# The attention loop of a two-layer graph network: the order of work on VectorE and TensorE within a step

## The chip, the cores and the metric

One core of a Trainium2 chip runs one program. The metric is device time in microseconds, the median of several runs. One execution was profiled.

## The reference

3125 nodes with 128 features, 53125 directed edges sorted by their target, 32 features per edge. The change touches the first layer, which is attention over edges:

```python
Q, K, V = h @ Wq + bq, h @ Wk + bk, h @ Wv + bv          # 8 heads of 16
scores  = sum(Q[dst] * K[src]) * scale + (edge_attr @ We + be)
exp_s   = exp(scores - segment_max(scores, dst)[dst])
denom   = segment_sum(exp_s, dst) + 1e-10
agg     = segment_sum(exp_s / denom[dst] * V[src], dst)
x       = x + agg @ Wo + bo
```

The second layer (a graph convolution with degree weights) works from the result and from the degrees of the nodes. The change does not touch it, apart from one by-product: how often each node is a source is counted in the attention loop.

## The kernel before, in words

**Groups and steps.** The edges go in 32 groups of 1664: 128 partitions with 13 consecutive edges each (T = 13, tiles t = 0 to 12). The tiles form four chunks: 0-3, 4-7, 8-11 and 12. Because edges are sorted by target, the targets of a group lie in a window of 128 nodes. One step g of the loop treats group g's scores and maxima ("edges") and finishes the sums of group g - 1 ("nodes"). The first and second steps and the last three are written out, the ones between are a hardware loop of two steps. Most tiles have two buffers, by the parity of the group.

**Each engine has its own program**, in order; semaphores tie them together.

- *POOL* (L648 on) gathers rows of kv_tab by source, one indirect DMA per tile (L668). Tile 0 and tile 8 wait until the weighing of group g - 2 has read the buffer, tile 7 waits until the tiles before it in its chunk have landed.
- *SP* loads, per group: attr_s (L526, L528), dloc_b (L519, each edge's target within the window, sent to all partitions), qwin (L534, the window's queries), and xwin (L541). Its loop is `load_edges(k)`, `store_nodes(k - 2)`, `load_nodes(k)`. `store_nodes` (L549) waits for the new rows of its group, which VectorE makes in the step after that group's scores. So `load_edges(k)` comes in the queue behind the wait for new_rows of group k - 3, which VectorE makes in step k - 2.
- *PE*, in step g: `query(g, (2, 3))` (L1554) picks each edge's query row with the one-hots ST; chunk c waits until the product of chunk c - 2 has read its PSUM bank. Then `window_sums(g - 1)` (L1566): 26 matmuls that sum the weighted values per node with the one-hots S, and the carry from the window before (L1572, L1574). Then the counts of sources (L1587), the transposes for the two scans (L1591 to L1602), the transpose of the average (L1597), the output product (L1607, L1608), and the first half of the next group's queries with the bias products (L1534, L1538).
- *DVE*, in step g: `scores` makes four products (L935) with per-head sums (L941), adds the bias (L952), makes the source one-hots (L905), and the front scan of maxima (L957). `combine(g - 1)` takes the carry (L1019 to L1024), makes shift (L868), S for tile 12 (L872) and ST (L880, `row_one_hots`, which waits for dloc_b) for the group g + 1, adds the sums (L1031), runs the scan over partitions (L968), and averages (L1036 to L1041). Then `backward` (L974 to L976), the partition scan back (L987 to L992), `shifted` (L997 to L999), `new_rows` (L1050, L1051), the counts (L912), the carry's factor (L1004), and `weigh` (L1012), which multiplies the values by their weights.
- *ACT* makes S for tiles 0 to 11 (L1378, L1381) once the window sums have released it, copies the average's transpose (L1387), and takes the exponentials (L1391, L1397).

The scans are chained: front scan on DVE, transpose on PE, scan over partitions on DVE, transpose on PE, back scan on DVE, and the same again.

Of the kernel before, what the change touches and what calls it, by code (L numbers as in the profile page):

```python
# [51 lines left out]
TB = CH[2][0]  # L52

# [73 lines left out]
def build(nc, x, src_t, dst_t, dst_before, dst_after, dst_first, dst_run, src_run, attr, wqkv, bqkv, we, be, wo, bo, w1t, b1,  # L127
# [12 lines left out]
    with ExitStack() as ctx:  # L140
# [584 lines left out]
        def _(dve):  # L725
# [200 lines left out]
            def scores(g, b, st, more):  # L926
# [18 lines left out]
                product(0)  # L945
                for c in range(NCH):
                    if c + 1 < NCH:
                        product(c + 1)
                    per_head(c)
# [65 lines left out]
            def combine(g, b, st, edges, more, next_st):  # L1015

# [4 lines left out]
                if more:  # L1021
                    shift_matrix(g + 2, b, s_rc, s_S)
# [4 lines left out]
                if more:  # L1027
                    edge_one_hots(g + 2, b, s_S, TA)
                    row_one_hots(g + 2, b)
                st.sync()  # L1030
                V.tensor_tensor(R[:, b, :], R[:, b, :], ps_r[:, 0:C + 1], ALU.add).then_inc(s_R, 1)  # L1031
                if edges:
                    scan_partitions(g + 1, 1 - b, next_st)
                dve.wait_ge(s_R, g + 1)
                r3 = R[:, b, 0:C].rearrange("p (h e) -> p h e", h=H)
                st.mark(V.tensor_scalar(rden[:].unsqueeze(2), r3[:, :, DH:DH + 1], 1e-10, None, ALU.add))  # L1036
                if edges:
                    first_row(g + 1, next_st)
                st.sync()
# [19 lines left out]
            def step(g, b, edges=True, nodes=True, more=True, far=True):  # L1059

                A = Steps(nc, dve, s_dA, NA * g)
                B = Steps(nc, dve, s_dB, NB * (g - 1))
                if edges:
                    scores(g, b, A, more)
                if nodes:
                    combine(g - 1, 1 - b, B, edges, edges and more, A)
                    B.check(NB)
                else:
                    scan_partitions(g, b, A)
                    first_row(g, A)  # L1070
                    shift_matrix(g + 1, 1 - b, s_rc, s_S)
                    edge_one_hots(g + 1, 1 - b, s_S, TA)
                    row_one_hots(g + 1, 1 - b)
                if edges:
                    backward(g, b, A)
                    if far:
                        set_idx(g + 2, b, s_idx)
                    scan_partitions_back(g, b, A)
                    shifted(g, b, A)
                if nodes:  # L1080
                    new_rows(g - 1, 1 - b)
                if edges:
                    add_counts(g)
                    factor(g)
                    weigh(g, b)
                    A.check(NA)
# [412 lines left out]
        def _(pe):  # L1499
# [58 lines left out]
            def window_sums(g, b, bias_read=True):  # L1558
# [4 lines left out]
                for t in range(T):  # L1563
                    if t == TB:
                        pe.wait_ge(s_wv, 2 * g + 2)
                    mm = M.matmul(ps_r[:, 0:C + 1], S[:, b, t, :], wv[:, t, :], start=(t == 0), stop=(t == T - 1))  # L1566
# [3 lines left out]
                if bias_read:  # L1570
# [5 lines left out]
            def step(g, b, edges=True, nodes=True, more=True):  # L1576
                if edges:
                    query(g, b, (2, 3))
                if nodes:
                    window_sums(g - 1, 1 - b, edges)  # L1580
                if edges:

# [7 lines left out]
                    pe.wait_ge(s_v1, g + 1)  # L1590
                    M.transpose(p_v1, f1[:, :, T - 1], ident[:]).then_inc(s_v1T, 1)  # L1591
                if edges:
                    wait_apart(pe, s_cf, g + 1, (s_part, 1))
                    M.transpose(p_c1, c1[:, b, 0:P], ident[0:H, 0:H]).then_inc(s_cfT, 1)
                if nodes:
                    pe.wait_ge(s_agn, g)
                    M.transpose(ps_f[:, 0:D], agn[:], ident[:]).then_inc(s_agTp, 1)  # L1597
                if edges:
# [3 lines left out]
                    M.transpose(p_c2, c2[:, 1:P + 1], ident[0:H, 0:H]).then_inc(s_cbT, 1)  # L1602
                if nodes:
# [5 lines left out]
                if edges and more:  # L1609
                    query(g + 1, 1 - b, (0,))  # L1610
# [173 lines left out]
```

## Time and profile before

| | us |
|---|---|
| median of 3 runs | 1093.63 (1091.49 to 1094.42) |
| the profiled execution | 1094.45 |
| its span, first to last instruction | 1092.3 |
| busy: PE / DVE / ACT / POOL | 884.8 / 734.0 / 393.6 / 661.5 |
| mean granted clock of TensorE, share of full | 0.753 |

The attention loop runs from about 60 to 738 us. What follows is the second layer. Busy time is an average over both: a full engine is not necessarily the one that sets the time, which the chain of waits shows. The granted clock is a share of 2.4 GHz; 0.50 is 1.2 GHz.

### The profile page before, as it was taken

Reading aid. Unit: us, or ns where it says so; the run is one execution under the profiler, and the core shown is the slowest. Engines: PE = TensorE matmul, PEld = TensorE weight load, DVE = VectorE, ACT = ScalarE, POOL = GpSimd, SP = SyncE. Lnnn points to the kernel's source line nnn. Section 1 sums busy time; section 2 is a strip of 40 time slices with the busy share of each in tenths; the row PEclk is TensorE's granted clock in tenths of the full one; section 3 lists DMA queues with packets and bytes.
Section 4 is the critical chain, followed back from the end, with each engine's and each line's share of the span. In section 5 each row is a group of like instructions: output and inputs, shape, how many; then the busy total and the mean of one; then the engine's idle time right before and its main releaser. Section 6 shows DMA issues by size and latency. Waiting matters only on the chain.

```text
span 1092.3 us, 20358 instructions
## 1 busy us (share of the span) xinstructions
PE 884.8 (81%) x4860; PEld 734.9 (67%) x4860; DVE 734.0 (67%) x2772; ACT 393.6 (36%) x1091; POOL 661.5 (61%) x629
## 2 busy tenths in 40 slices
PE   4548878988888987888998888873599989898994
PEld 2237767877787876777887787762277676676664
DVE  8746576576576666667667657648867767686863
ACT  1532232233233223224224223302745645464640
POOL 0166767776776776776676776600267676667673
PEclk9866766676676676667667667665699999999997
DMA  5553433443443433443443343301212222212221
GB/s 151 166 168 98 130 117 110 141 117 106 142 119 104 142 121 109 118 141 113 119 138 115 110 145 113 114 21 64 80 50 68 59 65 53 67 53 65 58 66 37
DMA packets 87845, 111.18 MB, mean 102 GB/s; under 512 B 20787, under 2 KB 65791, under 8 KB 87807
## 3 DMA queue, kind: packets, MB, share of 16 engines
q0 software_dynamic: 26624, 68.20, 21.5%
q1 hardware_dynamic: 61191, 42.64, 13.4%
q8 instruction: 12, 0.20, 0.1%
q14 instruction: 18, 0.15, 0.0%
HBM read 99.83 MB, written 10.95 MB: 101 GB/s over the span
## 4 chain that ended last, share of the span: by engine, by line
POOL 42%; issue 24%; DMA 15%; DVE 11%; PE 7%; POOLq 1%; DVEq 0%; SPq 0%; ACT 0%
POOL kv L668 26%; POOL kv L703 16%; DMA kv<-kv_tab,idx 9%; DMA kv<-hs_tab,idx 4%; PE ps_r L1566 1%; PE ps_q L1554 1%; DVE ST L880 1%; DMA kv_tab<-qkv 1%; DVE wv L1012 1%; PE ps_q L1516 1%; DVE sc L941 1%; PE ps_f L1608 1%; DVE st L748 1%; PE ps_f L1607 1%; DVE qkv L1267 1%
## 5 line engine op out<-in xcount | busy, mean ns | idle before, releaser
L668 POOL DMA_INDIRECT kv<-kv_tab,idx x416 | 462.1, 1111 | 249.8 <-issue 166.9
L703 POOL DMA_INDIRECT kv<-hs_tab,idx x208 | 199.1, 957 | 166.2 <-DMA hs_tab<-qkv 70.8
L1378 ACT ACTIVATE S<-iota,nloc 128x128 f32<-128x128 f32 x384 | 122.1, 389 | 381.3 <-PE ps_r L1566 380.2
L1554 PE MATMUL ps_q<-qwin,ST 128*128 128x128 f32 x832 | 205.6, 431 | 2.2 <-DVE ST L880 2.2
L935 DVE TENSOR_TENSOR prod<-kv,ps_q 128x512 f32<-128x512 f32 (+1 forms) x128 | 74.6, 583 | 175.0 <-DMA kv<-kv_tab,idx 106.0
L1554 PEld LDWEIGHTS ps_q<-qwin,ST 128*128 128x128 f32 x832 | 186.1, 329 | 3.2 <-issue 2.3
L1566 PE MATMUL ps_r<-wv,S 128*128 128x137 f32 x832 | 140.0, 341 | 1.8 <-DVE wv L1012 1.8
L1566 PEld LDWEIGHTS ps_r<-wv,S 128*128 128x128 f32 x832 | 139.9, 252 | 2.1 <-DVE wv L1012 2.1
L1697 PE MATMUL ps_r<-qkv,xt 128*128 128x128 f32 x800 | 92.0, 275 | 1.4 <-ACT xt L1468 1.4
L1697 PEld LDWEIGHTS ps_r<-qkv,xt 128*128 128x128 f32 x800 | 90.6, 192 | 1.8 <-issue 1.8
L1705 PE MATMUL ps_f<-kv,S 128*128 128x128 f32 x416 | 60.4, 313 | 25.4 <-DMA kv<-hs_tab,idx 25.4
L1457 ACT ACTIVATE S<-iota,nloc 128x128 f32<-128x128 f32 x208 | 67.0, 387 | 38.9 <-PE ps_f L1689 38.9
L1705 PEld LDWEIGHTS ps_f<-kv,S 128*128 128x128 f32 x416 | 57.9, 226 | 30.3 <-issue 18.4
L1538 PEld LDWEIGHTS ps_c<-we,attr_s 128*128 128x128 f32 (+1 forms) x256 | 63.0, 321 | 19.9 <-DMA attr_s<-in_attr 12.1
L1538 PE MATMUL ps_c<-we,attr_s 128*128 128x32 f32 (+1 forms) x256 | 65.8, 378 | 11.9 <-DMA attr_s<-in_attr 11.9
L941 DVE TENSOR_REDUCE sc<-prod 128x32 f32<-128x512 f32 (+1 forms) x128 | 71.5, 580 | 0.0
L1012 DVE TENSOR_TENSOR wv<-kv,wv 128x1024 f32<-128x1024 f32 x64 | 62.1, 1006 | 0.2 <-ACT wv L1397 0.2
L1381 ACT ACTIVATE S<-S 128x512 f32<-128x512 f32 x96 | 60.5, 630 | 3.0
L1587 PE MATMUL ps_f<-oh_lo,oh_hi 128*50 128x64 bf16 x416 | 56.7, 302 | 0.0
L1284 DVE TENSOR_SCALAR wv<-iota_b,bwd_reset 128x128 bf16<-128x128 bf16 x208 | 55.9, 269 | 0.0
L1283 DVE TENSOR_SCALAR ST<-bwd_reset 128x800 bf16<-128x800 f16 x112 | 48.5, 433 | 6.1 <-PE ps_c L1680 6.1
L1587 PEld LDWEIGHTS ps_f<-oh_lo,oh_hi 128*50 128x50 bf16 x416 | 48.9, 172 | 0.8
(245 smaller groups left out, 1287.3 us busy)
## 6 DMA issues: line engine op xcount, KB each, us to landing
dloc_b<-dloc_tab SPq DMA_DIRECT2D x32, 416.0 KB, 5.0
kv<-kv_tab,idx POOLq DMA_INDIRECT x416, 3.9
attr_s<-in_attr SPq DMA_DIRECT2D x32, 192.0 KB, 2.9
kv<-hs_tab,idx POOLq DMA_INDIRECT x208
kv_tab<-qkv SPq DMA_DIRECT2D x5, 640.0 KB, 4.0
x_tab<-x SPq DMA_DIRECT2D x32, 64.5 KB
qwin<-q_tab SPq DMA_DIRECT2D x32, 64.0 KB, 4.0
xwin<-in_x SPq DMA_DIRECT2D x32, 64.0 KB, 1.8
```

The costliest lines, as they stand in the source:

```text
L668: pool.indirect_dma_start(out=kv[:, b, t, :], out_offset=None, in_=kv_tab, in_offset=bass.IndirectOffsetOnAxis(ap=idx[:, b, t:t + 1], axis ...
L703: pool.indirect_dma_start(out=kv[:, j, t, 0:D], out_offset=None, in_=hs_tab, in_offset=bass.IndirectOffsetOnAxis(ap=idx[:, j, t:t + 1], ax ...
L935: V.tensor_tensor(prod[:, c % 2, 0:w, :], kv[:, b, t0:t1, 0:D], ps_q[c % 2][:, 0:w * D].rearrange("p (t d) -> p t d", d=D), ALU.mult).then ...
L941: st.mark(V.tensor_reduce(sc[:, :, t0:t1].rearrange("p h t -> p t h"), prod[:, c % 2, 0:t1 - t0, :].rearrange("p t (h d) -> p t h d", d=DH ...
L1012: V.tensor_tensor(w4[:, t0:t1, :, 0:DH], kv[:, b, t0:t1, D:2 * D].rearrange("p t (h d) -> p t h d", d=DH), w4[:, t0:t1, :, DH:DH + 1].to_b ...
L1378: A.activation(S[:, b, t, :], iota[:], ACT.Abs, bias=nloc[:, g, t:t + 1] if known(g) else nloc[:, bass.ds(g, 1), t:t + 1].rearrange("p g t ...
L1538: mm = M.matmul(p_bias[:, 4 * H * k:4 * H * k + w], attr_s[0:r, b, k, :], we4[0:r, 0:w], start=False, stop=k == 3)
L1554: mm = M.matmul(ps_q[c % 2][:, (t - t0) * D:(t - t0 + 1) * D], ST[:, b, t, :], qwin[:, b, :], start=True, stop=True)
L1566: mm = M.matmul(ps_r[:, 0:C + 1], S[:, b, t, :], wv[:, t, :], start=(t == 0), stop=(t == T - 1))
L1587: mm = M.matmul(ps_f[0:HI, 3 * D:3 * D + LO], oh_hi[:, b, :, t], oh_lo[:, b, :, t], start=(t == 0), stop=(t == T - 1))
L1697: M.matmul(ps_r[:, 0:D], counts[:, i, :], hs_t[:, i, :], start=(i == 0), stop=False)
L1705: M.matmul(sum_banks[1][:, 0:D], S[:, j, t, :], kv[:, j, t, 0:D], start=(t == 0), stop=False)
```

## The change

It changes the order of work within a step, on VectorE and on TensorE; no instruction is added or dropped, and SP, POOL and ACT keep their programs.

- VectorE: `row_one_hots(g + 1)` moves from the combine to right behind the first score product of step g. The partition scan comes ahead of the carry. The carry, the addition of the sums and the averaging are split: the carry stands ahead of `backward`, the addition behind it, the averaging behind the partition scan back. `first_row`, shift and S for tile 12 move behind `shifted`.
- TensorE: the transpose of the front scan moves into the window sums, ahead of tile 11 (TV = T - 2). The transpose of c1 comes ahead of the source counts. The transpose of the average moves behind the two transposes of the back scan, and the first query chunk of the next group ahead of the output product.

```diff
--- before.py
+++ after.py
@@ -50,6 +50,7 @@
 TA = CH[2][1]
 HALF = 7
 TB = CH[2][0]
+TV = T - 2
 
 
 class Steps:
@@ -943,6 +944,8 @@
                                             AX_X, ALU.add))
 
                 product(0)
+                if more:
+                    row_one_hots(g + 1, 1 - b)
                 for c in range(NCH):
                     if c + 1 < NCH:
                         product(c + 1)
@@ -1012,31 +1015,26 @@
                     V.tensor_tensor(w4[:, t0:t1, :, 0:DH], kv[:, b, t0:t1, D:2 * D].rearrange("p t (h d) -> p t h d", d=DH),
                                     w4[:, t0:t1, :, DH:DH + 1].to_broadcast([P, t1 - t0, H, DH]), ALU.mult).then_inc(s_wv, 1)
 
-            def combine(g, b, st, edges, more, next_st):
-
+            def carry(g, b, st):
 
                 dve.wait_ge(s_rc, g + 1)
                 st.mark(V.tensor_scalar(fb[:], p_fb, 1.0, None, ALU.add))
                 st.mark(V.tensor_copy(R[:, b, C:C + 1], p_rc[:, C:C + 1]))
-                if more:
-                    shift_matrix(g + 2, b, s_rc, s_S)
                 st.sync()
                 st.mark(V.tensor_tensor(R[:, b, 0:C].rearrange("p (h e) -> p h e", h=H),
                                         p_rc[:, 0:C].rearrange("p (h e) -> p h e", h=H),
                                         fb[:].unsqueeze(2).to_broadcast([P, H, DH + 1]), ALU.mult))
-                if more:
-                    edge_one_hots(g + 2, b, s_S, TA)
-                    row_one_hots(g + 2, b)
+
+            def add_sums(g, b, st):
+
                 st.sync()
                 V.tensor_tensor(R[:, b, :], R[:, b, :], ps_r[:, 0:C + 1], ALU.add).then_inc(s_R, 1)
-                if edges:
-                    scan_partitions(g + 1, 1 - b, next_st)
+
+            def average(g, b, st):
+
                 dve.wait_ge(s_R, g + 1)
                 r3 = R[:, b, 0:C].rearrange("p (h e) -> p h e", h=H)
-                st.mark(V.tensor_scalar(rden[:].unsqueeze(2), r3[:, :, DH:DH + 1], 1e-10, None, ALU.add))
-                if edges:
-                    first_row(g + 1, next_st)
-                st.sync()
+                st.then(V.tensor_scalar(rden[:].unsqueeze(2), r3[:, :, DH:DH + 1], 1e-10, None, ALU.add))
                 st.then(V.reciprocal(rden[:], rden[:]))
                 V.tensor_tensor(agn[:].rearrange("p (h d) -> p h d", h=H), r3[:, :, 0:DH],
                                 rden[:].unsqueeze(2).to_broadcast([P, H, DH]), ALU.mult).then_inc(s_agn, 1)
@@ -1062,21 +1060,27 @@
                 B = Steps(nc, dve, s_dB, NB * (g - 1))
                 if edges:
                     scores(g, b, A, more)
+                if edges:
+                    scan_partitions(g, b, A)
                 if nodes:
-                    combine(g - 1, 1 - b, B, edges, edges and more, A)
-                    B.check(NB)
-                else:
-                    scan_partitions(g, b, A)
-                    first_row(g, A)
-                    shift_matrix(g + 1, 1 - b, s_rc, s_S)
-                    edge_one_hots(g + 1, 1 - b, s_S, TA)
-                    row_one_hots(g + 1, 1 - b)
+                    carry(g - 1, 1 - b, B)
                 if edges:
                     backward(g, b, A)
+                if nodes:
+                    add_sums(g - 1, 1 - b, B)
+                if edges:
                     if far:
                         set_idx(g + 2, b, s_idx)
                     scan_partitions_back(g, b, A)
+                if nodes:
+                    average(g - 1, 1 - b, B)
+                    B.check(NB)
+                if edges:
                     shifted(g, b, A)
+                    first_row(g, A)
+                    if more:
+                        shift_matrix(g + 1, 1 - b, s_rc, s_S)
+                        edge_one_hots(g + 1, 1 - b, s_S, TA)
                 if nodes:
                     new_rows(g - 1, 1 - b)
                 if edges:
@@ -1555,7 +1559,12 @@
                                       start=True, stop=True)
                     mm.then_inc(s_qt, 1)
 
-            def window_sums(g, b, bias_read=True):
+            def turned_front(g):
+
+                pe.wait_ge(s_v1, g + 1)
+                M.transpose(p_v1, f1[:, :, T - 1], ident[:]).then_inc(s_v1T, 1)
+
+            def window_sums(g, b, edges=True):
 
                 pe.wait_ge(s_wv, 2 * g + 1)
                 pe.wait_ge(s_Sa, (NCH - 1) * (g + 1))
@@ -1563,11 +1572,13 @@
                 for t in range(T):
                     if t == TB:
                         pe.wait_ge(s_wv, 2 * g + 2)
+                    if edges and t == TV:
+                        turned_front(g + 1)
                     mm = M.matmul(ps_r[:, 0:C + 1], S[:, b, t, :], wv[:, t, :], start=(t == 0), stop=(t == T - 1))
                 mm.then_inc(s_agg, 1)
                 if not (known(g) and g == 0):
                     pe.wait_ge(s_R, g)
-                if bias_read:
+                if edges:
                     pe.wait_ge(s_sc, g + 2)
                 M.matmul(p_rc, shift[:, b, :], R[:, 1 - b, :], start=True, stop=True)
                 pe.wait_ge(s_facd, g + 1)
@@ -1578,7 +1589,11 @@
                     query(g, b, (2, 3))
                 if nodes:
                     window_sums(g - 1, 1 - b, edges)
+                elif edges:
+                    turned_front(g)
                 if edges:
+                    wait_apart(pe, s_cf, g + 1, (s_part, 1))
+                    M.transpose(p_c1, c1[:, b, 0:P], ident[0:H, 0:H]).then_inc(s_cfT, 1)
 
                     pe.wait_ge(s_oh, 2 * g + 2)
                     if not (known(g) and g == 0):
@@ -1587,19 +1602,15 @@
                         mm = M.matmul(ps_f[0:HI, 3 * D:3 * D + LO], oh_hi[:, b, :, t], oh_lo[:, b, :, t],
                                       start=(t == 0), stop=(t == T - 1))
                     mm.then_inc(s_hist, 1)
-                    pe.wait_ge(s_v1, g + 1)
-                    M.transpose(p_v1, f1[:, :, T - 1], ident[:]).then_inc(s_v1T, 1)
-                if edges:
-                    wait_apart(pe, s_cf, g + 1, (s_part, 1))
-                    M.transpose(p_c1, c1[:, b, 0:P], ident[0:H, 0:H]).then_inc(s_cfT, 1)
-                if nodes:
-                    pe.wait_ge(s_agn, g)
-                    M.transpose(ps_f[:, 0:D], agn[:], ident[:]).then_inc(s_agTp, 1)
-                if edges:
                     pe.wait_ge(s_v2, g + 1)
                     M.transpose(p_v2, bx[:, :, 0], ident[:]).then_inc(s_v2T, 1)
                     wait_apart(pe, s_cb, g + 1, (s_part, 1))
                     M.transpose(p_c2, c2[:, 1:P + 1], ident[0:H, 0:H]).then_inc(s_cbT, 1)
+                if nodes:
+                    pe.wait_ge(s_agn, g)
+                    M.transpose(ps_f[:, 0:D], agn[:], ident[:]).then_inc(s_agTp, 1)
+                if edges and more:
+                    query(g + 1, 1 - b, (0,))
                 if nodes:
                     pe.wait_ge(s_agT, g)
                     if not (known(g) and g == 1):
@@ -1607,7 +1618,6 @@
                     M.matmul(ps_f[:, D:2 * D], ones_row[:], bo_s[:], start=True, stop=False)
                     M.matmul(ps_f[:, D:2 * D], agT[:], wo_s[:], start=False, stop=True).then_inc(s_o, 1)
                 if edges and more:
-                    query(g + 1, 1 - b, (0,))
                     bias(g + 1, 1 - b, (0, 1))
                     query(g + 1, 1 - b, (1,))
                     bias(g + 1, 1 - b, (2, 3))
```

## Rows read from the trace of the kernel before

**Rows 1.** The page, part 4: the chain that ended last, by engine.
```profile
POOL 42%; issue 24%; DMA 15%; DVE 11%; PE 7%; POOLq 1%; DVEq 0%; SPq 0%; ACT 0%
```

**Rows 2.** Timeline of POOL: start, length, line, operation, [idle before it <- releaser].
```profile
312.62 2.63 POOL L668 DMA_INDIRECT kv<-kv_tab,idx  x1 [0.30 <-issue]
...
331.95 0.96 POOL L668 DMA_INDIRECT kv<-kv_tab,idx  x1 [2.49 <-DMA kv<-kv_tab,idx]
```

**Rows 3.** Timeline of DVE in steps 1 and 29: the copy that closes new_rows.
```profile
103.09 0.14 DVE L1051 COPY x<-R 128x1 f32<-128x1 f32 x1
...
685.89 0.14 DVE L1051 COPY x<-R 128x1 f32<-128x1 f32 x1
```

**Rows 4.** Timeline of DVE, one step of the loop.
```profile
314.36 0.67 DVE L935 TENSOR_TENSOR prod<-kv,ps_q 128x512 f32<-128x512 f32 x1
317.11 0.69 DVE L935 TENSOR_TENSOR prod<-kv,ps_q 128x512 f32<-128x512 f32 x1 [2.08 <-PE ps_q L1554]
...
321.57 0.69 DVE L935 TENSOR_TENSOR prod<-kv,ps_q 128x512 f32<-128x512 f32 x1 [3.18 <-DMA kv<-kv_tab,idx]
...
326.31 1.07 DVE L880 TENSOR_SCALAR ST<-dloc_b,imj 128x1664 f32<-128x1664 bf16 x1
...
327.97 0.23 DVE L1036 TENSOR_SCALAR rden<-R 128x8 f32<-128x8 f32 x1
...
328.47 0.37 DVE L1041 TENSOR_TENSOR agn<-R,rden 128x128 f32<-128x128 f32 x1
...
330.30 0.41 DVE L987 TENSOR_TENSOR_SCAN c<-line,ps_b 8x128 f32<-8x128 f32 x1 [0.43 <-PE ps_b L1600]
...
330.92 0.14 DVE L992 TENSOR_SCALAR dfac<-dfac 8x1 f32<-8x1 f32 x1
...
332.92 0.14 DVE L1051 COPY x<-R 128x1 f32<-128x1 f32 x1
...
333.24 1.21 DVE L1012 TENSOR_TENSOR wv<-kv,wv 128x1024 f32<-128x1024 f32 x1
```

**Rows 5.** Waits of SP's queue, 150 to 700 us: total, times, longest.
```profile
SPq L84 <- DVE x L1051: 389.3, 26, 15.6
```

**Rows 6.** Timeline of SP's queue, one step.
```profile
312.65 0.35 SPq L549 DMA_DIRECT2D x_tab<-x  x1
...
315.64 0.34 SPq L519 DMA_DIRECT2D dloc_b<-dloc_tab  x1
```

**Rows 7.** The tile dloc_b, whole span: durations ns min/median/max, first and last start.
```profile
L519 SPq DMA_DIRECT2D dloc_b<-dloc_tab x32: 339/340/423, 57.6 to 689.4; - x32
L880 DVE TENSOR_SCALAR ST<-dloc_b,imj x32: 1068/1078/1206, 63.1 to 699.8; 128x1664 f32<-128x1664 bf16 x32
...
DMA to landing us min/median/max: 4.3/5.0/5.5
```

**Rows 8.** Timeline of PE, the same step.
```profile
320.08 4.86 PE L1566 MATMUL ps_r<-wv,S 128*128 128x137 f32 x26
324.77 0.40 PE L1572 MATMUL ps_c<-R,shift 128*128 128x137 f32 x2
...
325.41 1.77 PE L1587 MATMUL ps_f<-oh_lo,oh_hi 128*50 128x64 bf16 x13
327.11 0.28 PE L1591 MATMUL ps_b<-ident,f 128*8 128x128 f32 x1
...
330.96 0.79 PE L1607 MATMUL ps_f<-bo_s,ones_row 1*128 1x128 f32 x2
...
332.27 1.92 PE L1554 MATMUL ps_q<-qwin,ST 128*128 128x128 f32 x8
```

**Rows 9.** Groups of instructions, 150 to 650 us: busy us, mean ns.
```profile
L1566 PE MATMUL ps_r<-wv,S 128*128 128x137 f32 x624 | 106.2, 343 | 0.0
```

**Rows 10.** Timeline of PE, the window sums of the last step.
```profile
727.24 6.12 PE L1566 MATMUL ps_r<-wv,S 128*128 128x137 f32 x26 [1.83 <-DVE wv L1012]
```

**Rows 11.** Windows: busy by engine, then granted clock, DMA share, GB/s.
```profile
323.80:330.60 6.80, 4.39 (x31) 3.42 (x29) 6.06 (x23) 5.05 (x15) 4.44 (x5) 0.98 0.34 102
330.70:334.00 3.30, 3.15 (x13) 2.84 (x13) 2.38 (x11) 1.11 (x3) 1.75 (x2) 0.50 0.11 29
```

## The prediction

> **What bounds the kernel now.** I read the page's chain first, to see which engine ends the span: POOL's gathers and the issue time between them hold it [rows 1]. So I next looked at POOL alone through one step of the loop. A gather takes 0.95 us and the next follows 0.30 us later, so 13 of them are 16.3 us. Two things come on top: the eighth waits 2.5 us for the first ones to land, and one gather of each step takes 2.63 us instead of 0.95 [rows 2]; it lies beside the weighing of the values (L1012, 1.94 us in all). Together these make the step. The closing copy of new_rows (L1051) goes from 103.09 in step 1 to 685.89 in step 29: 582.8 us over 28 steps, **20.8 us a step** [rows 3].
>
> VectorE is not full. It sits idle 2.1 us before the second score product, for TensorE's query, and 3.2 us before the third, for rows that POOL has only just gathered [rows 4]. A change that only makes VectorE or TensorE quicker can therefore gain next to nothing. One that delays them costs nothing up to the slack, and everything beyond it.
>
> **The one moved instruction that matters** is row_one_hots (ST, L880, 1.07 us). In the kernel before it runs at 326.31, 11.3 us behind the first product's end [rows 4]. After the change it stands directly behind the first product. It reads dloc_b, which SP loads. SP's queue has one wait per step that counts, for the rows of new_rows: 389 us over 26 steps [rows 5]. Only then come the store of x2 (312.65) and, 2.99 us later, the load of dloc_b (315.64) [rows 6]. Whose load is it? There are 32 loads, the last at 689.4, and 32 ST, the last at 699.8 [rows 7]; that last ST is made in step 30, so the load of a group is issued 10 us ahead of its ST, at the end of the step before. The diff changes nothing on SP. So the load that the moved ST needs is issued only now, and it takes 5.0 us to land (4.3 to 5.5) [rows 7].
>
> **The step after, worked out.** Time zero is the end of new_rows' copy: 332.92 + 0.14 = 333.06 in [rows 4], and 0.36 us ahead of the store, so 312.29 for the step of [rows 6].
> - The load is issued at 0.36 + 2.99 = 3.35 and lands at 8.35. The first product is over at 315.03 - 312.29 = 2.7. VectorE waits 5.6 us.
> - ST from 8.4; the next instruction starts 1.0 later: second product 9.4 to 10.1. Before it stood at 317.11, that is 4.8.
> - TensorE's last query tile may overwrite its bank only when the second product has read it, and the window sums stand behind it in the queue. Two matmuls, by 1.92 us for eight [rows 8]: 0.5. The sums start at 10.6, where before they started at 7.8 (320.08) [rows 8]. **This is the part that no slack covers.**
> - The sums: 26 matmuls. Their mean in the loop is 106.2 / 24 = 4.4 us [rows 9]; the last step, where TensorE had idled 1.8 us before them, has 6.1 [rows 10]. After the change TensorE idles some 4 us ahead of them (q2 is over at about 6). I take 5.2, between the two. The front scan's transpose now stands inside: 0.15. The carry's four matmuls: 0.65 (324.77 to 325.41) [rows 8]. They end at **16.6**; before 13.1.
> - From there to the end of new_rows: transpose of c1 0.15; the source counts 1.7 (325.41 to 327.11), which now stand ahead of the back scan's transpose; that transpose and its hand-over 0.45; partition scan back and the two dfac 0.75 (330.30 to 331.06); the averaging, moved here, 0.9 (327.97 to 328.84); its transpose 0.2; the first query chunk, now ahead of the output product, 2.05 at half clock and by an estimate half of that, 1.1, at full; output product and new_rows 2.1 (330.96 to 333.06) [rows 4, 8]. Sum 7.4 to 8.3. Before it was 333.06 - 325.41 = 7.65. TensorE's granted clock is 0.98 until 3.4 us behind the counts and 0.50 after [rows 11]; the chunk now begins about 2.2 us behind them, so I take it near full: 7.5.
>
> New step: 16.6 + 7.5 = 24.1 us, **3.3 us more**. It applies to 29 steps (2 to 30: the loads of groups 0 to 2 are issued ahead of the loop, and step 31 makes no ST). 29 x 3.3 = 96 us. Two single terms cancel: in step 1 the chain behind the scan is about 1.5 us longer, and step 31, with the first query chunk done early, about 1.6 us shorter.
>
> Parts with one answer: carry, shift, S for tile 12 and isf only change places; shift, S and isf (0.2 us each) fall into the wait for the output product, which hides them. ScalarE's one-hots need no more than before. That ST, shift and S leave the front of the combine frees about 1.4 us of VectorE, but TensorE's sums are what is late there. POOL gets slack: it has some 20.7 us of work in a step of 24, so its waits move to the weighing. The rest of the program (to 60 us, and from 738 us) is untouched.
>
> **Sum:** the profiled execution took 1094.45 us (span 1092.3, and 2.2 us around it that the change doesn't touch); plus 96 is **1190**. The median of the runs is 1093.63, 0.8 under the profiled one, which is less than I can tell. All unknowns at their low end (landing 4.3, sums 3.6, chunk 1.1) would give about 21.7 us a step, 1120; all at their high end (5.5, 6.1, 2.05) 26 us, 1245.
>
> **Rivals.**
> - *Half clock throughout.* With the longer idle, TensorE may not rise to 2.4 GHz inside the sums at all, as in the last step [rows 10]: 6.1 instead of 5.2, and the chunk at 2.05. Step 25.9, 1094 + 29 x 5.1 = 1242. For it: the drop after each pause [rows 11]. Against: in the step shown the sums begin at 320.08 and the clock is up from 323.8 on [rows 8, 11], though TensorE had paused for most of the 3.4 us before 330.7 in each step there too. Chance 0.15. The Trainium skill (TensorE: Matmul & The Clock Gate, "Loop structure matters more than you think") says that a long DMA wait between matmuls leaves TensorE cold; by it the sum would be this one. The rows bear it out in the last step, not in the loop.
> - *The wait is absorbed.* VectorE has 5.3 us of idle there, the wait and ST take 6.6, and the front gets 1.4 shorter behind it. If TensorE's sums were not held by the second product, POOL would go on setting 20.8 us and the time would stay at 1094. Against it: the order of TensorE's queue, and 10.6 against 7.8. Chance 0.05.
> - *Faster.* POOL loses 1.7 us to each weighing. It issues nothing in the 2.5 us up to 331.95, and the weighing starts at 333.24 [rows 2, 4]. From 1.3 us earlier on it would begin to fall into that pause and cost POOL less. At most 2.3 us leave VectorE's path (ST 1.0, shift and S 0.4, averaging 0.9), so at best 1.0 us a step, 30 us, 1064. It needs dloc_b landed before its ST; the queue of SP says otherwise [rows 6, 7], and the averaging was moved, not removed. Chance 0.03. The Trainium skill (GPSIMD Engine Reference, Specifications) says that GpSimd's SBUF interfaces suffer from VectorE instructions with two SBUF inputs, which the weighing is; the trace agrees, 2.63 us beside it.
>
> **Numbers.** The forecast case has 0.77, half clock 0.15, absorbed 0.05, faster 0.03. The range, 1153 to 1235, holds steps of 22.8 to 25.7 us: most of the forecast's bounds and the near part of the half-clock case. Some 0.3% is what a measurement of this kernel can tell from no change. Faster 0.03, same 0.05, slower 0.92.
>
> **What would show it.** ST (L880 before) waits for DMA dloc_b about 5 us in each of 29 steps; the second product follows it with no wait for TensorE; the third no longer waits for kv; the window sums start 10.6 us behind new_rows' end; TensorE is idle some 4 us ahead of them; POOL waits for the weighing instead of being the chain; step 24 us. The forecast is wrong if ST starts within 3 us of the first product, if the sums start unchanged at 7.8, or if POOL's gathers still follow each other without a pause beyond the one in the middle.

## The result and the profile after

The changed kernel takes 1179.33 us (median of 10 runs, 1174.74 to 1180.72) against 1089.72 for the kernel before in the same comparison: ratio **1.0809** (95% interval 1.0785 to 1.0833), slower by 89.6 us. The forecast was 1190, which is 96 us more than the profiled execution (1094.45) it was added to. The two profiled executions, 1094.45 and 1179.07, are 84.6 us apart: the one before lay at the upper end of its runs. A kernel's runs within 1.5% of its fastest count as fast, and every ratio here is of such runs; only one kernel, the last, had others.

The page's chain and its costliest groups, of the changed kernel:

```profile
PE 36%; DMA 17%; POOL 14%; issue 13%; DVE 12%; SPq 6%; DVEq 1%; POOLq 0%; ACT 0%; ACTq 0%
PE ps_r L1577 13%; POOL kv L704 12%; DMA dloc_b<-dloc_tab 11%; PE ps_q L1558 6%; PE ps_f L1602 4%; DMA kv<-hs_tab,idx 3%; POOL kv L669 2%; PE ps_f L1619 2%; PE ps_f L1618 2%; DVE prod L936 2%; PE ps_r L1707 2%; DMA kv<-kv_tab,idx 1%; DVE c L990 1%; SPq L527 1%; SPq L513 1%
...
L881 DVE TENSOR_SCALAR ST<-dloc_b,imj 128x1664 f32<-128x1664 bf16 x32 | 36.5, 1139 | 162.5 <-DMA dloc_b<-dloc_tab 162.5
```

Of the 42% that POOL had in the chain before [rows 1], the gathers of this loop were 26% of the span, the largest item; they are now 2%. The load of dloc_b is 11%. VectorE has stood idle for it 162.5 us ahead of ST, where before it was 3.3 us, once. The waits of the loop (total, times, longest) say who now waits for whom:

```profile
DVE ST L881 <- DMA dloc_b<-dloc_tab: 125.2, 23, 6.3
POOL kv L669 <- DVE wv L1015: 113.4, 23, 6.1
PEld ps_q L1558 <- DVE prod L936: 102.4, 23, 5.4
...
DVE x L1048 <- PE ps_f L1619: 47.8, 24, 2.7
```

Each of the first three comes once a step. None of the three is a wait for an engine with too much work; each waits for something that was itself kept waiting. ST waits 5.4 us for its load, TensorE 4.5 us for the second product behind ST, and POOL, which set the pace before, 4.9 us for the weighing. The timeline of VectorE and SP's queue, one step:

```profile
317.69 0.14 DVE L1049 COPY x<-R 128x1 f32<-128x1 f32 x1
...
318.20 0.36 SPq L550 DMA_DIRECT2D x_tab<-x  x1
...
319.89 0.67 DVE L936 TENSOR_TENSOR prod<-kv,ps_q 128x512 f32<-128x512 f32 x1
...
321.52 0.34 SPq L520 DMA_DIRECT2D dloc_b<-dloc_tab  x1
...
326.43 1.09 DVE L881 TENSOR_SCALAR ST<-dloc_b,imj 128x1664 f32<-128x1664 bf16 x1 [5.87 <-DMA dloc_b<-dloc_tab]
327.43 0.68 DVE L936 TENSOR_TENSOR prod<-kv,ps_q 128x512 f32<-128x512 f32 x1
...
341.31 0.14 DVE L1049 COPY x<-R 128x1 f32<-128x1 f32 x1
```

It is the circle of the forecast: new rows (end 317.83), store, load issued 3.7 us later, landed, ST 8.6 us behind the new rows. A step ends with its new rows; this one takes 23.6 us. The idle times that [rows 4] had ahead of the second and third product are gone; they have all been moved ahead of ST. TensorE in the same step:

```profile
328.17 0.80 PE L1558 MATMUL ps_q<-qwin,ST 128*128 128x128 f32 x2 [4.58 <-DVE prod L936]
328.75 4.57 PE L1577 MATMUL ps_r<-wv,S 128*128 128x137 f32 x22
333.16 0.27 PE L1565 MATMUL ps_b<-ident,f 128*8 128x128 f32 x1
333.27 0.63 PE L1577 MATMUL ps_r<-wv,S 128*128 128x137 f32 x4
333.74 0.40 PE L1583 MATMUL ps_c<-R,shift 128*128 128x137 f32 x2
...
334.45 1.77 PE L1602 MATMUL ps_f<-oh_lo,oh_hi 128*50 128x64 bf16 x13
...
338.34 1.19 PE L1558 MATMUL ps_q<-qwin,ST 128*128 128x128 f32 x8
339.46 0.79 PE L1618 MATMUL ps_f<-bo_s,ones_row 1*128 1x128 f32 x2
```

The sums start 10.9 us behind the new rows (before 7.8, [rows 8]); the carry is done and the next transpose starts at 16.5; the new rows end 7.1 us later. Steps differ by up to 1.7 us from each other. Averaged over 28 of them (3 to 30, from the timelines), ST starts at 8.2 us, the sums at 10.6, the carry is done at 16.4, and the rest takes 7.4: 23.8 us.

### The profile page after: what moved, and what is told of

It is laid out like the page before. It is cut to its first block, busy times and chain, and to the rows that moved or that the text cites. A ratio compares the mean times of both kernels' runs of the same rounds, so it can differ in the third digit from the quotient of the medians.

```text
span 1176.9 us, 20358 instructions
## 1 busy us (share of the span) xinstructions
PE 892.8 (76%) x4860; PEld 743.5 (63%) x4860; DVE 745.2 (63%) x2772; ACT 390.0 (33%) x1091; POOL 616.3 (52%) x629
## 3 DMA queue, kind: packets, MB, share of 16 engines
q0 software_dynamic: 26624, 68.20, 19.9%
q1 hardware_dynamic: 61191, 42.64, 12.4%
## 4 chain that ended last, share of the span: by engine, by line
PE 36%; DMA 17%; POOL 14%; issue 13%; DVE 12%; SPq 6%; DVEq 1%; POOLq 0%; ACT 0%; ACTq 0%
PE ps_r L1577 13%; POOL kv L704 12%; DMA dloc_b<-dloc_tab 11%; PE ps_q L1558 6%; PE ps_f L1602 4%; DMA kv<-hs_tab,idx 3%; POOL kv L669 2%; PE ps_f L1619 2%; PE ps_f L1618 2%; DVE prod L936 2%; PE ps_r L1707 2%; DMA kv<-kv_tab,idx 1%; DVE c L990 1%; SPq L527 1%; SPq L513 1%
## 5 line engine op out<-in xcount | busy, mean ns | idle before, releaser
L669 POOL DMA_INDIRECT kv<-kv_tab,idx x416 | 416.4, 1001 | 375.6 <-issue 156.2
L1558 PEld LDWEIGHTS ps_q<-qwin,ST 128*128 128x128 f32 x832 | 171.1, 301 | 137.1 <-DVE prod L936 130.5
L1577 PE MATMUL ps_r<-wv,S 128*128 128x137 f32 x832 | 169.5, 384 | 1.8 <-DVE wv L1015 1.8
L1577 PEld LDWEIGHTS ps_r<-wv,S 128*128 128x128 f32 x832 | 167.5, 293 | 3.4 <-DVE wv L1015 2.1
L881 DVE TENSOR_SCALAR ST<-dloc_b,imj 128x1664 f32<-128x1664 bf16 x32 | 36.5, 1139 | 162.5 <-DMA dloc_b<-dloc_tab 162.5
```

What stands on the lines that cost most here:

```text
L669: pool.indirect_dma_start(out=kv[:, b, t, :], out_offset=None, in_=kv_tab, in_offset=bass.IndirectOffsetOnAxis(ap=idx[:, b, t:t + 1], axis ...
L1558: mm = M.matmul(ps_q[c % 2][:, (t - t0) * D:(t - t0 + 1) * D], ST[:, b, t, :], qwin[:, b, :], start=True, stop=True)
```

## The experiments

All ratios are against the kernel before, run on the same chip at the same time (its medians lay between 1087.7 and 1091.9 us). Where two variants from different sections are set against each other in us, some 4 us can come from that. "Mean step" is the mean of 29 steps (2 to 30) in the profiled execution: 20.8 us before, 23.8 changed.

**ST alone moved to the front.** The kernel before, with this and nothing else:

```diff
                 product(0)
+                if more:
+                    row_one_hots(g + 1, 1 - b)
                 for c in range(NCH):
...
                     edge_one_hots(g + 2, b, s_S, TA)
-                    row_one_hots(g + 2, b)
...
                     edge_one_hots(g + 1, 1 - b, s_S, TA)
-                    row_one_hots(g + 1, 1 - b)
```

> The kernel before, with row_one_hots (ST) alone moved behind the first score product; every other part of the change is left out. Theory (the moved ST waits for dloc_b, holds the second product, and with it the window sums): ST waits about 5.5 us in each of some 29 steps, the sums start about 10.7 us behind new_rows' end, a step takes 23.5 to 24.5 us, and the kernel lands at 1170 to 1195 us, with the whole slowdown. Rival (the slowdown comes from the new order of TensorE and the moved averaging): a step stays near 21 us, under 1110 us.

Measured: 1181.13 us, ratio 1.0854 (1.0809 to 1.0898). The waits of the loop:

```profile
DVE ST L880 <- DMA dloc_b<-dloc_tab: 126.0, 23, 6.4
POOL kv L668 <- DVE wv L1014: 118.0, 24, 5.7
```

The mean step is 23.8 us. The one moved instruction makes the whole slowdown. All the other edits together neither add to it nor take from it by more than the intervals can tell. They are not without effect, though: one of them costs what the rest save, as the fifth experiment shows.

**ST alone put back.** The changed kernel, with:

```diff
                 product(0)
-                if more:
-                    row_one_hots(g + 1, 1 - b)
...
                     carry(g - 1, 1 - b, B)
+                if edges and more:
+                    row_one_hots(g + 1, 1 - b)
```

> The changed kernel with ST alone put back: row_one_hots behind the carry, as before; all else of the change stays. Theory (only ST's place costs; POOL sets the step again): no wait of ST for dloc_b, 20.8 us a step, 1085 to 1100 us. Rival (TensorE's new order, with the first query chunk ahead of the output product, is a bound of its own): 22 us a step or more, 1125 us or more.

Measured: 1090.63 us, ratio 1.0028 (1.0005 to 1.0050). The loss is gone, and nothing is won: the rest of the new order, without ST's move, costs between zero and half a percent.

**The load one group earlier.** The changed kernel, VectorE and TensorE untouched; SP loads dloc_b of group g + 1 at the end of the loads for group g (the last two groups written out):

```diff
-            def load_edges(g, b):
+            def load_edges(g, b, ahead=True):
...
-                load_dloc(g, b)
...
                 sp.dma_start(qwin[:, b, :], q_tab[bass.ds(w, P), :]).then_inc(s_qwin[b], 16)
+                if ahead:
+                    load_dloc(g + 1, 1 - b)
...
+                load_dloc(0, 0)
                 load_edges(0, 0)
```

> The changed kernel with the load of dloc_b issued one group earlier on SP's queue (the end of load_edges for group k loads dloc_b of group k + 1), VectorE and TensorE as changed. Theory: the load is there when ST asks, the wait of 5.4 us goes, POOL's gathers set the step again at 20.8 us, and the time is that of the kernel before within 1%: 1080 to 1100 us; nothing is gained on it, because POOL's queue is the same. Rival (with the wait gone the reordering shortens the step, by letting the weighing fall into POOL's pause): under 1075 us. Second rival (TensorE's order bounds): over 1110 us.

Measured: 1100.10 us, ratio 1.0110 (1.0068 to 1.0151). The wait has gone, and so has 86% of the gap to the kernel before:

```profile
318.86 0.67 DVE L942 TENSOR_TENSOR prod<-kv,ps_q 128x512 f32<-128x512 f32 x1
...
324.11 0.69 DVE L942 TENSOR_TENSOR prod<-kv,ps_q 128x512 f32<-128x512 f32 x1 [3.98 <-DMA kv<-kv_tab,idx]
```

VectorE waits for gathered rows again, as before. This confirms that it is the late load, and not ST's 1.0 us ahead of the second product, that costs. It ends just above the 1100 us that were expected, some 1% above the kernel before. That percent is only in part accounted for. The mean step of the profiled executions is 21.0 us against 20.8, and POOL's gathers lose 2.4 us a step to being lengthened, against 2.2 before: ST now follows the weighing and the first product, and a gather that starts beside the weighing ends only just behind ST (2.6 to 3.9 us instead of 0.95). Cause and size fit, but no run isolates it.

**ST behind the second product.** This was to show that the wait reaches the end through TensorE's queue:

```diff
                     if c + 1 < NCH:
                         product(c + 1)
+                    if c == 0 and more:
+                        row_one_hots(g + 1, 1 - b)
                     per_head(c)
```

> The changed kernel with ST one place later, behind the second score product. VectorE still waits for dloc_b just as late, but TensorE's last query tile and the window sums are free to go. Theory (3 of the 5.6 us reach the end only through TensorE's sums): the sums start near 8 us behind new_rows' end, ST still waits some 4 us, what is late next is the front scan (about 13.5 us) whose transpose stands inside the sums; step about 22.2 us, 1125 to 1145 us. Rival (VectorE's own wait is the whole cost): step as in the changed kernel, 1170 to 1185 us.

Measured: 1175.76 us, ratio 1.0814 (1.0768 to 1.0860): as slow as the changed kernel, and inside the rival's range, not mine. **My theory fell here.** The timeline of TensorE and VectorE in one step, which begins with new_rows ending at 317.61:

```profile
323.58 3.26 PE L1577 MATMUL ps_r<-wv,S 128*128 128x137 f32 x22
...
326.19 1.09 DVE L881 TENSOR_SCALAR ST<-dloc_b,imj 128x1664 f32<-128x1664 bf16 x1 [4.89 <-DMA dloc_b<-dloc_tab]
...
330.95 0.36 DVE L960 TENSOR_TENSOR_SCAN f<-fwd_reset,sc 128x104 f32<-128x104 f32 x1
...
331.37 0.32 PE L1565 MATMUL ps_b<-ident,f 128*8 128x128 f32 x1 [4.52 <-DVE f L960]
331.48 1.12 PE L1577 MATMUL ps_r<-wv,S 128*128 128x137 f32 x4
```

The sums do start early, at 6.0 us, and 22 of their 26 matmuls are over 4.5 us before the front scan is. But the scan's transpose now stands inside the sums, and the scan starts 13.3 us behind the new rows, hardly earlier than in the changed kernel (14.0), because VectorE still sits out the wait. What is left of the early start is then lost to the clock. Windows of that kernel (busy of PE, PEld, DVE, ACT, POOL, then granted clock, DMA share, GB/s):

```profile
323.40:327.00 3.60, 3.45 (x24) 3.24 (x23) 0.81 (x1) 0.00 (x0) 2.89 (x3) 0.83 0.76 244
327.00:331.30 4.30, 0.00 (x0) 0.00 (x0) 4.20 (x11) 0.00 (x0) 1.46 (x3) 1.00 0.21 61
331.40:333.60 2.20, 2.20 (x10) 1.94 (x10) 0.93 (x3) 0.83 (x3) 1.66 (x2) 0.51 0.19 60
333.70:335.40 1.70, 1.70 (x14) 1.53 (x14) 1.51 (x8) 1.67 (x6) 1.40 (x2) 0.50 0.33 92
```

TensorE idles from 327.0 to 331.3 and comes back at 1.2 GHz. The last four matmuls of the sums take 1.12 us where the changed kernel has 0.63, and the first query chunk, further on, takes 2.07 us instead of 1.19:

```profile
313.51 2.07 PE L1558 MATMUL ps_q<-qwin,ST 128*128 128x128 f32 x8
```

Over 28 steps the carry is done at 15.4 us instead of 16.4, and the part behind it takes 8.3 us instead of 7.4, the query chunk alone 2.05 instead of 1.42; the mean step is 23.7 us against 23.8. So the wait has two ways to the end, the sums and the front scan, and freeing one leaves the other. The scan itself came when I had said (13.4 us on average, 13.5 expected); what I had not counted was half clock for everything behind it.

**The first query chunk put back behind the output product.** The changed kernel, with:

```diff
-                if edges and more:
-                    query(g + 1, 1 - b, (0,))
                 if nodes:
                     pe.wait_ge(s_agT, g)
...
                 if edges and more:
+                    query(g + 1, 1 - b, (0,))
                     bias(g + 1, 1 - b, (0, 1))
```

> The changed kernel with the first query chunk put back behind the output product; ST stays behind the first product. Theory (the loop's time is now the circle new rows, load of dloc_b, ST, sums, scans, new rows, and whatever stands in it counts once a step): the output product starts 1.1 to 1.2 us earlier in each step (the chunk took 1.19 us there), so new_rows and the load come earlier by as much: 29 x 1.15 = 33 us less, 1140 to 1155 us. Rival (the wait for dloc_b only fills up with what is saved elsewhere, as slack): unchanged, 1174 to 1182 us.

Measured: 1147.27 us, ratio 1.0492 (1.0430 to 1.0554): 32 us less than the changed kernel, where 33 were expected. The wait for dloc_b is nearly as long as ever (5.3 us on average instead of 5.4, its longest 6.4), so nothing was absorbed in it: what leaves the circle leaves the time.

That the total fits so well is partly luck, because its parts are not the 1.15 us a step that I summed. Over 28 steps the chunk that left had taken 1.42 us on average, for it often ran at less than full clock; in its place the output product now waits some 0.4 us for ScalarE's copy of the average:

```profile
308.67 0.78 PE L1616 MATMUL ps_f<-bo_s,ones_row 1*128 1x128 f32 x2 [0.43 <-ACT agT L1391]
```

Together the part from the average's transpose to the new rows is 0.96 us shorter. Another 0.26 us come ahead of the carry's end, which makes 1.2. The steps also scatter, from 21.4 to 24.1 us. This kernel holds all the other edits but the chunk's move. Against ST moved alone (ratio 1.0854) they save 1.2 us a step (22.7 instead of 23.8), and the chunk's move gives as much back. That is why the changed kernel and ST moved alone take the same time.

**POOL's pause moved: three kernels.** If the loop is POOL's, what shortens POOL's step should shorten the kernel. The kernel before, ST and all as it was:

```diff
-                        if t == HALF:
+                        if t == 10:
```

> The kernel before with one number changed: in the attention loop POOL waits for the landing ahead of tile 10 instead of tile 7; all else as before. The weighing on VectorE starts 13.9 us behind the start of tile 12's gather, and POOL's pause would then lie 12.7 to 16.3 us behind it, around the whole weighing. Theory (POOL sets the step, and loses 1.7 us to each weighing): up to 1.7 us less in each of 31 steps, 1035 to 1055 us. Rival (the long gather beside the weighing is not caused by it, or VectorE and TensorE have no room): 1080 us or more.

Measured: 1082.44 us, ratio 0.9931 (0.9910 to 0.9952). Far less than expected, and in the rival's range (1080 or more). The chain of the page, then the timeline of POOL and VectorE:

```profile
PE 43%; POOL 21%; DVE 14%; issue 12%; DMA 8%; DVEq 1%; POOLq 0%; SPq 0%; ACT 0%; ACTq 0%
...
323.50 0.95 POOL L668 DMA_INDIRECT kv<-kv_tab,idx  x1 [0.30 <-issue]
...
326.88 2.86 POOL L668 DMA_INDIRECT kv<-kv_tab,idx  x1 [2.44 <-DMA kv<-kv_tab,idx]
326.99 1.94 DVE L1012 TENSOR_TENSOR wv<-kv,wv 128x1024 f32<-128x1024 f32 x2
```

In this step the weighing starts 0.1 us after the pause ends, and the gather beside it takes 2.86 us. In most steps the two overlap a little: the pause ends some 0.9 us behind the new rows, the weighing starts 0.2 us behind them, and the gather takes 1.9 to 2.1 us.

I had overlooked what the chain says. POOL's gathers of this loop are 7% of it, and TensorE has 43%. With the pause here it is TensorE and VectorE that set the step (queries, sums, carry, ST, the scans, the output product), at 20.4 us. They were only 0.4 us a step from being the bound in the kernel before, so most of what POOL could have saved was not to be had: the second half of my rival, that VectorE and TensorE have no room.

> The kernel before with POOL's pause ahead of tile 11. With the pause ahead of tile 10 the third product stood 3.7 us behind tile 12's gather instead of 2.3 and the weighing 16.5 us behind it, just past the pause (13.9 to 16.4). One tile later the pause lies 14.7 to 17.2 us behind it. Theory (the weighing costs POOL 1.7 us where they meet): it now falls into the pause, 1 to 1.7 us less a step than before, 1040 to 1065 us. Rival (the weighing moves with the pause again, because the later gathers land later): 1075 us or more.

Measured (`t == 11`): 1086.71 us, ratio 0.9968 (0.9939 to 0.9998), where I had expected 1040 to 1065; the rival's 1075 or more came true. Now the weighing lies ahead of the pause instead of past it:

```profile
308.70 1.94 DVE L1012 TENSOR_TENSOR wv<-kv,wv 128x1024 f32<-128x1024 f32 x2
309.71 1.74 POOL L668 DMA_INDIRECT kv<-kv_tab,idx  x1 [0.30 <-issue]
...
314.26 0.94 POOL L668 DMA_INDIRECT kv<-kv_tab,idx  x1 [2.80 <-DMA kv<-kv_tab,idx]
```

I had counted the pause from tile 12's gather, as if that point stood still. Here POOL's gathers are in the chain again (31% of the span). They lose 1.5 us a step to being lengthened instead of 2.2, but the pause has grown from 2.5 to 3.1 us (60.3 / 24 and 77.7 / 25), so next to nothing is left. Neither run decides the theory: in the first POOL is not the bound, in the second the two don't meet. With the load one group ahead as well:

> The same with dloc_b also loaded one group ahead. In the kernel before ST does not wait for it, so the load's place should matter only by what it shares the DMA engines with. Theory: within 8 us of the kernel before with the same pause. Rival (the load's traffic beside the last gathers is what makes them land late): 10 us or more away from it.

Measured: 1082.79 us, ratio 0.9934 (0.9905 to 0.9963), 4 us from the run before it, within the 8 expected, so where dloc_b's load lies costs the kernel before little.

**Pause and load moved in the changed kernel.** Three variants:

> The changed kernel with dloc_b loaded one group ahead, and POOL's pause ahead of tile 11 (in that kernel the weighing starts about 15.3 us behind tile 12's gather). Theory as for the pause in the kernel before: 1.7 us less in each step, 1040 to 1065 us, if TensorE's queue, which now has the longer chain behind the front scan, lets it. Rival (the changed order has no room below 20.6 us a step): 1085 us or more.

> The changed kernel with ST behind the carry again, and POOL's pause ahead of tile 10. Its weighing starts 13.2 us behind tile 12's gather, inside the pause (12.7 to 16.3 us). Theory: 1035 to 1055 us, like the kernel before with the same pause, since ST's place was all that cost. Rival (the rest of the change costs once POOL is quicker): 15 us or more above the kernel before with the same pause.

> The changed kernel with dloc_b loaded ahead, POOL's pause ahead of tile 11, and the first query chunk behind the output product again. The weighing lay just inside the pause and ST just behind it, where it still lengthened a gather by 0.7 to 1.0 us. The chunk's move makes both 1.1 us earlier. Theory: 0.5 to 1 us less a step than with the chunk ahead (1069 us), 1040 to 1058 us. Rival (TensorE's first product of the next group comes later and holds the sums): no gain, 1065 us or more.

The first: 1069.01 us, ratio **0.9810** (0.9760 to 0.9860), 31 us under the same kernel with the pause at tile 7, though 4 us above the 1065 expected. The interval reaches across 0.98, so it is not clear whether the gain over the kernel before is 2%. Here the weighing does fall into the pause, in part:

```profile
283.70 3.16 POOL L675 DMA_INDIRECT kv<-kv_tab,idx  x1 [2.50 <-DMA kv<-kv_tab,idx]
...
320.75 0.95 POOL L675 DMA_INDIRECT kv<-kv_tab,idx  x1 [0.30 <-issue]
...
322.13 1.94 DVE L1021 TENSOR_TENSOR wv<-kv,wv 128x1024 f32<-128x1024 f32 x2
324.00 0.67 DVE L942 TENSOR_TENSOR prod<-kv,ps_q 128x512 f32<-128x512 f32 x1
324.18 1.62 POOL L675 DMA_INDIRECT kv<-kv_tab,idx  x1 [2.48 <-DMA kv<-kv_tab,idx]
```

The gather behind it takes 1.62 us. That is not so in each step: in 11 of 28 a gather still takes over 2.5 us, as the first line shows. On average gathers lose 1.4 us a step to being lengthened where they lost 2.4 with the pause at tile 7, and the mean step is 19.9 us where it was 21.0. POOL's gathers are 28% of the span in this kernel's chain, TensorE 11%. So once the load is out of the way POOL's queue is the bound here, and 1.0 of the 1.1 us a step comes from gathers that are held less. The kernel before, with the same load and the same pause, has a ratio of 0.9934 (0.9905 to 0.9963), so the changed order can be used. That its longer path behind the scan is what puts the weighing into the pause fits this, and was not tested.

The second, ST put back and the pause at tile 10: 1088.62 us, ratio 0.9980 (0.9956 to 1.0004), no gain where 1035 to 1055 us were expected. The weighing (315.09) comes after the pause (ended 313.56), but TensorE has 49% of this kernel's chain and POOL's gathers of the loop 4%, so it is again not POOL that could shorten it.

The third, with the query chunk behind the output product: its four runs took 1050.03, 1064.56, 1068.18 and 1074.49 us (median 1066.37, where 1040 to 1058 was expected and the rival had 1065 or more). The ratio, 0.9700 (0.9600 to 0.9799), is that of the first two. It beats both kernels; whether it beats the first variant is open. Its profiled execution, the one of 1074.49 us, shows where the spread can come from, for it changes from one pattern to the other on its way:

```profile
308.90 1.94 DVE L1021 TENSOR_TENSOR wv<-kv,wv 128x1024 f32<-128x1024 f32 x2
309.19 2.48 POOL L675 DMA_INDIRECT kv<-kv_tab,idx  x1 [0.30 <-issue]
...
611.48 1.94 DVE L1021 TENSOR_TENSOR wv<-kv,wv 128x1024 f32<-128x1024 f32 x2
613.34 1.81 POOL L675 DMA_INDIRECT kv<-kv_tab,idx  x1 [2.46 <-DMA kv<-kv_tab,idx]
```

Up to step 21 the weighing lies ahead of the pause, a gather of each step but the last takes 2.3 to 2.6 us, and the steps 4 to 21 take 20.5 us on average. In steps 23 to 30 the weighing falls into the pause, no gather takes over 1.9 us, and a step takes 19.2. The same program thus shows both cases in one execution, 1.3 us a step apart. An estimate from these two figures: had all its steps been of the second kind, it would have taken 18 x 1.3 = 23 us less, 1051 us, which is what its fastest run took. What makes it change over is open.

## Why the prediction was right

- **What bounds the kernel before.** Right. With ST's wait removed in two ways (ST back, load ahead), the time returns to 1090 and 1100 us. With the load ahead, a change to POOL's queue alone then gives 31 us. What the prediction's list of POOL's work leaves out is a second gather of each step, lengthened beside ST (1.40 us at 326.81 in the step shown): its items add up to 16.3 + 2.2 + 1.7 = 20.2 us, not 20.8, and with the lengthened gathers at their measured 2.2 us instead of 1.7 it is 20.7. It also did not see that TensorE and VectorE were only 0.4 us a step behind POOL.
- **The moved ST meets its load.** Right, shown by moving ST alone (all of the slowdown) and by moving the load alone (most of it gone). The wait was put at 5.6 us and is 5.4 on average (125.2 / 23); the load lands 4.6 us behind its issue, and not 5.0 as [rows 7] had it. One clause is loose: the load is not issued "at the end of the step before" but, by the prediction's own times, at 3.35 us, when the first product is over. The conclusion rests on that time and stands.
- **The size.** New rows of step 1 and step 30 start their closing copy at 104.11 and 795.09, so a step is 23.8 us; before, 103.09 and 705.97 make 20.8. That is 3.0 us more over 29 steps, 88 us; I had 3.3 and 96. The terms, with their means over 28 steps: ST at 8.4 (measured 8.2), sums from 10.6 (10.6), carry done at 16.6 (16.4), from there to the new rows 7.5 (7.4). So every term is within 0.2 us, and about 0.2 of the 0.3 us that I had too much lie ahead of the carry's end. Within the terms some errors cancel: the averaging takes 0.7 us in the step shown and not 0.9, but the first query chunk takes 1.42 on average and not 1.1. It is at full clock (1.15 us) in 12 of the 28 steps, at half clock (2.07) in 5, and between in the others. "Near full" was right for the step shown (1.19) only.
- **The single terms.** Step 1 came out 1.0 us longer (1.5 forecast) and step 31 is 2.5 us shorter (17.1 against 19.7; forecast 1.6). I had left out the last stretch, from there to the end of the loop: it is 10.7 us instead of 12.4. This makes 88.1 + 1.0 - 2.5 - 1.7 = 84.9 us, and the spans differ by 84.6.
- **Where it was wrong.** "This is the part that no slack covers", said of TensorE's queue, is not the whole of it. The sums are held by the second product, but the front scan is nearly as late by VectorE's own wait, and its transpose was moved into the sums. Freed of one, the kernel is bound by the other at almost the same time. That I named 13.5 us for the scan in the expectation and still forecast a gain comes from having left the clock out: TensorE's pause before the transpose costs what the early start had won.
- **The rivals.** *Half clock throughout*: not so in this kernel. The changed kernel's sums, with the transpose, take 5.0 us in the step shown and 5.2 on average (4.5 to 5.8), where I had taken 5.35 and this rival would have 6.1 and more. The clock is up from 332 on:

```profile
317.80:323.60 5.80, 5.79 (x25) 5.34 (x24) 2.76 (x6) 0.00 (x0) 2.84 (x3) 0.50 0.37 103
323.60:328.10 4.50, 0.00 (x0) 0.00 (x0) 1.67 (x3) 0.00 (x0) 3.46 (x4) 0.50 0.62 199
328.20:332.00 3.80, 3.80 (x17) 3.80 (x18) 3.70 (x9) 0.00 (x0) 1.30 (x2) 0.50 0.24 69
332.00:334.40 2.40, 2.40 (x19) 2.24 (x18) 1.32 (x4) 0.34 (x2) 1.79 (x3) 0.90 0.25 68
```

  The sums do begin at 0.50 after 4.5 us of idle, but the wait is not what brought the clock down: it read 0.50 through the 5.8 us of queries before the wait as well. It is the kernel with ST behind the second product that shows a fall over an idle stretch, from 1.00 to 0.51. The Trainium skill (TensorE: Matmul & The Clock Gate, "Loop structure matters more than you think") says that a long DMA wait between matmuls leaves TensorE cold; that kernel's rows agree with it, and this one's neither bear it out nor speak against it.

  *The wait is absorbed*: no. *Faster*: its mechanism is real but did not act here. POOL now waits for the weighing, so nothing collides. A gather held less beside the weighing gives about 1 us a step once the load is ahead and the pause in the right place. The Trainium skill (GPSIMD Engine Reference, Specifications) states contention between GpSimd and VectorE instructions with two SBUF inputs; the trace agrees, with 2.48 us for a gather that lies beside the weighing and 0.95 for one that lies beside none of these.

## What to carry to other kernels

Before an instruction is moved forward in one engine's queue, look up when its operands are issued, not only when they were needed so far: a load that landed 5 to 6 us ahead of its use can be issued behind the very event that the use is moved next to. A wait so made on an engine with idle time is not absorbed by that idle time, if another queue (here TensorE's) or a later link of the same circle stands behind the waiting instruction. And once a loop is a circle of waits instead of one full queue, every small item in the circle counts once per turn: where a query chunk of 1.2 to 2.1 us stands made 32 us here. With POOL setting the step, the whole new order without ST's move, this chunk included, made at most half a percent. And before the engine that sets the time is made quicker, look how far behind it the next circle is: here it was 0.4 us a step, and three of the tries to speed POOL up ended at it or at a longer pause.

## What the hardware showed that was not expected

- In the kernel with ST behind the second product, TensorE's granted clock read 1.00 through 4.3 us of complete idle and 0.51 in the 2.2 us of work right after it. The pause costs at the next work and not where it lies.
- Work alone did not bring the clock up: in the changed kernel it read 0.50 from 317.8 to 323.6, with TensorE busy for 5.79 of those 5.80 us with the queries and bias products; it rose inside the window sums (0.90 in the stretch from 332.0 to 334.4).
- VectorE's weighing and POOL's pause move against each other when the pause is moved. The weighing started 0.2 us behind the new rows in both kernels, on average, and the pause went from ending 0.1 to 0.9 us behind them (tile 10) to beginning 0.8 us behind the weighing's end (tile 11).
- Moving a gather queue's pause by four tiles changed the kernel before by 0.3% (0.9968, 0.9939 to 0.9998), and made 3% in another order of VectorE and TensorE (1.0110 to 0.9810).
